# Layer 1: reading queries, keys and values back from DRAM chunk by chunk during the projection, masks in the norm and by row bands

## The chip, the cores and the metric

The kernel runs on 8 cores of one Trainium2 chip, in one program. Cores 0 to 3 (one die) work on image 0, cores 4 to 7 on image 1; each computes all tokens of its image up to layer 1's keys and values, and a quarter of them (12 of 48 rows) from there on. The metric is the device time of the slowest core, in microseconds (us). The cores exchange nothing.

## What is computed

Two "metaformer" layers on an image of 256 channels and 48 x 48 tokens, each an attention and a mixture of eight experts with residuals. The change is in layer 1's attention, which sums over boxes instead of a softmax. Cut to what matters:

```python
q = sigmoid(einsum('bchw,oc->bohw', x, Wq))      # x after a norm over channels
k = sigmoid(einsum('bchw,oc->bohw', x, Wk))
v = v / max(norm(v over the 32 channels of a head), 1e-12)
for w in (1, 2, 4):                              # boxes of 48, 24, 12 rows and columns
    wkv = box(integral(k x v)); wk = box(integral(k))
    outs.append((q . wkv) / (q . wk + 1e-6))     # per head, 8 heads of 32 channels
out = Wout @ concat(outs) + bout
```

## The kernel before, in words

Layer 1 starts with `layer_norm` (line 133), which writes the normed tokens as two float16 parts, xh and xl. Its SP program fetches four constants (`fetch`, line 172) and waits for them. Each stage is a block: all engines meet at its end, and SP clears the semaphores of the stage before (line 93) ahead of its first DMA.

`project` (line 326) makes queries, keys and values in six chunks of 384 tokens (`NCH` = 6, `CH` = 384, eight image rows each). Queries are made for the two chunks only that hold the core's own 576 tokens (`OWN.n`). TensorE multiplies in float16 parts, ScalarE applies the sigmoid (line 429) and writes the high half (`hi_ready`, line 431), VectorE writes the low half (`lo_ready`, line 455) and normalises the values (`v_ready`, line 472). POOL places the keys in k_spread for the denominator (line 484). The buffers hi, lo and v_tok have two halves, used by turns. SP stores high half, low half and values of each chunk to DRAM (lines 496, 498 and 503), each when it is ready, and at the end waits for all stores (line 506).

`window_attention` (line 999) then reads them back. Heads are worked in two groups of four. For a group, qs holds queries as 124 rows: high, high, low (3 x 32 channels) and 28 rows of guides, one for each of 12 rows and 16 columns; ks holds keys as high, low, high and 28 rows of penalties, so that the same matmul adds minus 64 for each query outside the box, which the following max with 0 turns into nothing. A phase is one (window, block of 16 columns) of a group; there are nine per group, 18 in all, in the order of `PHASES` (line 996). In a phase each step takes one tile of 128 keys: 4 bands of 4 image rows by 8 columns. TensorE does 16 score matmuls of 32 keys x 192 queries (line 1102), ScalarE (even steps, line 1160) or VectorE (odd, line 1181) takes the maximum with 0 into kept, and TensorE does 8 value matmuls (line 1116), three steps behind the scores. There are 15, 12 and 6 steps in the outer phases of windows 0, 1 and 2, and 18, 18 and 8 in their middle ones: 110 for a group and 220 in all. Phase p uses ks[p % 2]; masks of phase p are loaded when the scores of phase p - 2 are done, keys once per buffer and group. Phase 9 begins group 1. POOL builds the denominator meanwhile (lines 1194 to 1218), and TensorE sums it over heads ahead of phase 16 (`head_sums`, line 1126).

All loads of attention are issued by SP, in this order, so that what comes late in it stands behind all that precedes it:

```python
load_penalties(0)
load_queries(0)
load_keys(0, 0)
load_values(0)
load_penalties(1)
load_keys(0, 1)
load_queries(1)
load_values(1)
```

A mask is 504 KB and reads all 2304 keys' columns in one DMA (line 1063), the keys of a buffer are three DMAs of 576 KB (line 1059), the queries three of 144 KB (line 1053) and guides of 126 KB (line 1054), the values of a group 12 of 96 KB, one for each band (line 1070). TensorE waits for queries, keys and masks ahead of a phase's first score, and for all values of a group ahead of its first value matmul.

Of the kernel before, what the change touches and what calls it, by code (L numbers as in the profile page):

```python
# [132 lines left out]
def layer_norm(core, src, hi, lo, norm_const, eps_tile, span=WHOLE, whole=None, add_back=False, again=None, fetch=(), weights=()):  # L133
# [12 lines left out]
    with ExitStack() as ctx:  # L146
# [179 lines left out]
def project(core, xh, xl, wqk, wv, qk_dram, v_dram, v_cm, sigmoid, gates=None):  # L326
# [16 lines left out]
    with ExitStack() as ctx:  # L343
# [19 lines left out]
        k_placed = core.sem("k_placed")  # L363
# [113 lines left out]
        def _(pool):  # L477
            if sigmoid:
                _, k_spread, row_valid = gates
# [9 lines left out]
        def _(sp):  # L489
            for i in range(NCH // 2):  # L490
                for b in range(2):
                    c = 2 * i + b
                    chunk = ds(c * CH, CH)
                    first = tiles_of(c)[0]
                    sp.wait_ge(hi_ready, tiles_before(c + 1))
                    sp.dma_start(qk_dram[0, first * P:, chunk].rearrange("(m p) t -> p m t", p=P), hi[:, b, first:]).then_inc(hi_stored[b], 16)
                    sp.wait_ge(lo_ready, tiles_before(c + 1))
                    sp.dma_start(qk_dram[1, first * P:, chunk].rearrange("(m p) t -> p m t", p=P), lo[:, b, first:]).then_inc(lo_stored[b], 16)
                    if sigmoid:
                        sp.wait_ge(v_ready, c + 1)  # L500
                    else:
                        sp.wait_ge(vt_taken, 2 * c + 2)
                    sp.dma_start(v_dram[chunk, :].rearrange("(t p) c -> p t c", p=P), v_tok[:, b]).then_inc(v_stored[b], 16)
# [492 lines left out]
PHASES = [(0, 0), (2, 0), (1, 0), (0, 1), (2, 1), (1, 1), (2, 2), (1, 2), (0, 2)]  # L996


def window_attention(core, qk_dram, v_dram, penalties, guides, k_spread, q_gate, ones, head_sum, o_cm, rden):
# [12 lines left out]
    phases = [(g, w, block) for g in range(GROUPS) for w, block in PHASES]  # L1012
# [7 lines left out]
    with ExitStack() as ctx:  # L1020
        qs = [core.sb(ctx, "qs", [3 * HD + GUIDES, QUAD, OWN.n], F16) for _ in range(GROUPS)]
        ks = [core.sb(ctx, "ks", [3 * HD + GUIDES, QUAD, N], F16) for _ in range(2)]
        vs = [core.sb(ctx, "vs", [P, KT, P]) for _ in range(GROUPS)]
# [10 lines left out]
        boxed, cleared, rden_cleared, multiplied = (core.sem(n) for n in ("boxed", "cleared", "rden_cleared", "multiplied"))  # L1034
        ks_in, penalties_in = ([core.sem(n) for _ in range(2)] for n in ("ks_in", "penalties_in"))
        qs_in, vs_in = ([core.sem(n) for _ in range(GROUPS)] for n in ("qs_in", "vs_in"))
        block_ = ctx.enter_context(core.block())

        def band_of(row, quarter):

            return ((TILE_TOP + row * TILE_ROWS) // BAND + quarter) % BANDS

# [6 lines left out]
        def _(sp):  # L1049
            def load_queries(g):  # L1050
                for part, half in enumerate((0, 0, 1)):
                    rows = qk_dram[half, g * P:(g + 1) * P, 0:OWN.n].rearrange("(h r) t -> r h t", h=QUAD)
                    sp.dma_start(qs[g][part * HD:(part + 1) * HD], rows).then_inc(qs_in[g], 16)
                sp.dma_start(qs[g][3 * HD:], guides.unsqueeze(1).broadcast_to([GUIDES, QUAD, OWN.n])).then_inc(qs_in[g], 16)

# [1157 lines left out]
```

## Time and profile before

| | us |
|---|---|
| median of 3 runs (lowest, highest) | 1624.65 (1617.97, 1625.21) |
| the profiled execution | 1626.6 |
| its span on the slowest core, core 7 | 1624.8 |
| spans of the eight cores | 1582.4 to 1624.8 |
| TensorE busy in the span | 1318.4 |
| VectorE busy | 932.1 |
| ScalarE busy | 834.6 |
| POOL busy | 687.3 |

The profile is one execution, on its slowest core; times in it count from the span's start. "PE" is TensorE, "PEld" its weight loads, "DVE" VectorE, "ACT" ScalarE, "POOL" GpSimd, "SPq" the queue on which SP issues DMAs. `L1102` is line 1102 of the kernel. `ks<-qk_scratch` names what is written and what is read. The arrow in brackets names what ended an idle time; "issue" is a wait for nothing that the profile shows. The granted clock is a share of full speed. All times of rows are of core 7.

### The profile page before, as it was taken

Reading aid. Unit: us, or ns where it says so; the run is one execution under the profiler, and the core shown is the slowest. Engines: PE = TensorE matmul, PEld = TensorE weight load, DVE = VectorE, ACT = ScalarE, POOL = GpSimd, SP = SyncE. Lnnn points to the kernel's source line nnn. Section 1 sums busy time; section 2 is a strip of 40 time slices with the busy share of each in tenths; the row PEclk is TensorE's granted clock in tenths of the full one; section 3 lists DMA queues with packets and bytes.
Section 4 is the critical chain, followed back from the end, with each engine's and each line's share of the span. In section 5 each row is a group of like instructions: output and inputs, shape, how many; then the busy total and the mean of one; then the engine's idle time right before and its main releaser. Section 6 shows DMA issues by size and latency. Waiting matters only on the chain. (4 is left out here: it accounts for less than half of the span.)

```text
span 1624.8 us, 50572 instructions; the slowest of 8 cores (1582.4 to 1624.8 us)
## 1 busy us (share of the span) xinstructions
PE 1318.4 (81%) x22415; PEld 982.9 (60%) x22415; DVE 932.1 (57%) x1624; ACT 834.6 (51%) x1332; POOL 687.3 (42%) x507
## 2 busy tenths in 40 slices
PE   4868999999999999966227999999547359788788
PEld 3524666767666666635016888888435248686556
DVE  4457878878888878336013444444147526455458
ACT  3313878888788887814004556555106325454234
POOL 3042357666556676732700000000543599700144
PEclk9967999999999999985558999999768779999969
DMA  3366131132132122001724666665222492521021
GB/s 108 117 176 208 46 103 60 60 101 75 60 94 81 60 85 86 29 0 50 275 81 165 209 247 233 228 253 195 77 62 82 123 180 55 120 70 36 1 80 41
DMA packets 90562, 179.22 MB, mean 110 GB/s; under 512 B 9112, under 2 KB 73224, under 8 KB 84840
## 3 DMA queue, kind: packets, MB, share of 16 engines
q1 hardware_dynamic: 83288, 114.12, 24.6%
q0 software_dynamic: 7056, 61.87, 10.7%
q8 instruction: 176, 2.88, 0.7%
q14 instruction: 42, 0.34, 0.1%
HBM read 128.16 MB, written 47.78 MB: 108 GB/s over the span
## 5 line engine op out<-in xcount | busy, mean ns | idle before, releaser
L880 DVE TENSOR_REDUCE part_max<-m_ps 128x1 f32<-128x512 f32 (+1 forms) x720 | 422.9, 630 | 98.3 <-PE m_ps L707 94.9
L853 ACT ACTIVATE prob<-s_ps 128x1024 f32<-128x1024 f32 x324 | 329.0, 1023 | 97.3 <-PE s_ps L726 94.6
L707 PE MATMUL m_ps<-ks,qs 96*32 96x512 f16 (+1 forms) x2880 | 264.8, 372 | 16.3 <-DMA ks<-qk_scratch 12.6
L960 POOL TENSOR_TENSOR prob<-prob 128x1024 f32<-128x1024 f32 x72 | 171.2, 2377 | 224.0 <-ACT prob L853 224.0
L726 PE MATMUL s_ps<-qs,ks 128*32 128x256 f16 x5184 | 218.4, 274 | 12.3 <-ACT prob L853 6.3
L738 PE MATMUL acc_ps<-prob,vs 128*32 128x256 f32 x2592 | 217.8, 381 | 4.9 <-ACT taken_sb L791 3.1
L726 PEld LDWEIGHTS s_ps<-qs,ks 128*32 128x32 f16 x5184 | 157.7, 97 | 72.9 <-ACT prob L853 14.4
L1102 PE MATMUL s_ps<-qs,ks 124*32 124x192 f16 x3520 | 134.7, 255 | 55.0 <-DMA ks<-qk_scratch 28.0
L1181 DVE TENSOR_SCALAR kept<-s_ps 128x768 f32<-128x768 f32 x110 | 105.2, 957 | 107.8 <-PE s_ps L1102 107.8
L1653 ACT ACTIVATE h<-h_ps,tile_bias 128x256 f32<-128x256 f32 x200 | 92.0, 460 | 130.6 <-PE h_ps L130 130.5
L1160 ACT ACTIVATE kept<-s_ps 128x768 f32<-128x768 f32 x110 | 89.3, 812 | 131.7 <-PE s_ps L1102 131.7
L1102 PEld LDWEIGHTS s_ps<-qs,ks 124*32 124x32 f16 x3520 | 110.3, 100 | 69.3 <-issue 56.7
L1573 POOL DMA_INDIRECT w<-w_scratch,w_row x25 | 23.5, 939 | 286.8 <-PE y_ps L1633 256.6
L1116 PE MATMUL acc_ps<-kept,vs 128*32 128x192 f32 x1760 | 132.6, 338 | 8.1 <-issue 5.0
L707 PEld LDWEIGHTS m_ps<-ks,qs 96*32 96x32 f16 x2880 | 98.0, 97 | 59.4 <-DVE part_max L880 28.0
L1682 DVE TENSOR_TENSOR hl<-h,hh 128x256 f16<-128x256 f32 x200 | 85.0, 425 | 79.0 <-ACT hh L1658 79.0
L738 PEld LDWEIGHTS acc_ps<-prob,vs 128*32 128x32 f32 x2592 | 90.5, 109 | 58.4 <-ACT taken_sb L791 10.2
L745 PE MATMUL acc_ps<-prob,ones 128*32 128x256 f32 x1440 | 120.2, 379 | 0.0
L128 PE MATMUL h_ps<-x,w 128*128 128x256 f16 x400 | 109.9, 275 | 0.0
L129 PE MATMUL h_ps<-x,w 128*128 128x256 f16 x400 | 109.9, 275 | 0.0
L130 PE MATMUL h_ps<-x,w 128*128 128x256 f16 x400 | 109.8, 275 | 0.0
L1631 PE MATMUL y_ps<-w,hh 128*128 128x256 f16 x400 | 109.0, 273 | 0.0
(263 smaller groups left out, 2621.5 us busy)
## 6 DMA issues: line engine op xcount, KB each, us to landing
raw<-in_L_ffn_W SPq DMA_DIRECT2D x24, 1024.0 KB, 9.0
w_scratch<-parts SPq DMA_DIRECT2D x16, 1024.0 KB, 5.0
ks<-in_penalties SPq DMA_DIRECT2D x18, 504.0 KB
ks<-qk_scratch SPq DMA_DIRECT2D x12, 576.0 KB, 10.5
x_sorted<-zero SPq DMA_DIRECT2D x5, 1280.0 KB, 12.5
rows<-x_sorted SPq DMA_DIRECT2D x25, 256.0 KB, 10.2
y_sorted<-y SPq DMA_DIRECT2D x25, 256.0 KB, 4.3
v_scratch<-v_tok SPq DMA_DIRECT2D x12, 384.0 KB, 2.6
```

The costliest lines, as they stand in the source:

```text
L128: pe.matmul(out, w_hi, x_hi, start=first, stop=False)
L129: pe.matmul(out, w_hi, x_lo, start=False, stop=False)
L130: return pe.matmul(out, w_lo, x_hi, start=False, stop=last)
L707: mm = pe.matmul(m_ps[quarter * HD:(quarter + 1) * HD, n % BANKS, 0:size], qs[unit % Q_RING][0:3 * HD, h, first:first + HD], ks[unit // Q_ ...
L726: mm = pe.matmul(s_ps[i % 2][quarter * HD:(quarter + 1) * HD, h], ks[unit // Q_UNITS][:, h, first:first + HD], qs[unit % Q_RING][:, h], st ...
L738: mm = pe.matmul(acc_ps[h * HD:(h + 1) * HD, 0:QB], vs[unit // Q_UNITS][:, kt, h * HD:(h + 1) * HD], prob[:, i % PROBS, h], start=kt == 0, ...
L745: mm = pe.matmul(acc_ps[h * HD:(h + 1) * HD, QB:2 * QB], ones[:], prob[:, i % PROBS, h], start=False, stop=False)
L853: act.activation(prob[:, i % PROBS], s_ps[i % 2][:], ACT.Exp, scale=SCALE).then_inc(weighed, 1)
L880: dve.tensor_reduce(part_max[:, b, h * Q_TILES + tile, run:run + 1], m_ps[:, n % BANKS, 0:KEY_RUNS[run][1]], AX.X, ALU.max).then_inc(item_ ...
L960: pool.tensor_tensor(prob2[:, pair % 2], prob[:, i % PROBS], prob[:, (i + 1) % PROBS], ALU.add).then_inc(paired, 1)
L1102: mm = pe.matmul(out.rearrange("p (b t) -> p b t", b=OWN_ROWS // BAND), ks[p % 2][:, h, key:key + CELL], queries_of(qs[g][:, h], block), s ...
L1116: mm = pe.matmul(acc_ps[h * HD:(h + 1) * HD, p % 2, 0:QUERIES], vs[g][:, row * CELLS + col, h * HD:(h + 1) * HD], kept[:, n % KEPT, h], st ...
```

## The change

Queries' rows of both groups, the keys of group 0 (first buffer) and the values of group 0 are read back in `project`, each chunk's when the next chunk's stores have been issued, the last one's at the end; the projection ends when these loads have landed. The guides of both qs and the masks of the first two phases are fetched in the norm, behind its four constants. Attention starts with keys of group 0 for the second buffer and values of group 1. Masks are loaded for the bands that a phase uses: all twelve for windows 0 and 1 (one DMA), and eight for window 2 (two DMAs). The order of phases changes, for each group on its own. The SBUF tensors qs, ks and vs are allocated ahead of the norm. The work of TensorE, ScalarE, VectorE and POOL stays as it is.

```diff
@@ layer_norm
-                sp.dma_start(buffer[:], source).then_inc(fetched, 16)
+                sp.dma_start(buffer if isinstance(buffer, bass.AP) else buffer[:], source).then_inc(fetched, 16)
@@ project, SP
+            def load_heads(target, part, half, row, c, size):
+                span = slice(c * CH, c * CH + size)
+                sp.dma_start(target[part * HD:(part + 1) * HD, :, span],
+                             qk_dram[half, row:row + P, span].rearrange("(h r) t -> r h t", h=QUAD)).then_inc(spread, 16)
+
+            def spread_chunk(c):
+                b = c % 2
+                sp.wait_ge(hi_stored[b], 16 * (c // 2 + 1))
+                sp.wait_ge(lo_stored[b], 16 * (c // 2 + 1))
+                own = min(OWN.n - c * CH, CH)
+                if own > 0:
+                    for g, target in enumerate(gates[3]):
+                        for part, half in enumerate((0, 0, 1)):
+                            load_heads(target, part, half, g * P, c, own)
+                for part, half in enumerate((0, 1, 0)):
+                    load_heads(gates[4], part, half, C, c, CH)
+                sp.wait_ge(v_stored[b], 16 * (c // 2 + 1))
+                for band in range(c * CH // BAND_TOKENS, (c + 1) * CH // BAND_TOKENS):
+                    load_band(sp, gates[5], v_dram, 0, band).then_inc(spread, 16)
+
+            for c in range(NCH):
...
+                sp.dma_start(v_dram[chunk, :].rearrange("(t p) c -> p t c", p=P), v_tok[:, b]).then_inc(v_stored[b], 16)
+                if sigmoid and c:
+                    spread_chunk(c - 1)
+            if sigmoid:
+                spread_chunk(NCH - 1)
+                sp.wait_ge(spread, 16 * (2 * 6 + NCH * (3 + CH // BAND_TOKENS)))
...
+def load_band(sp, target, v_dram, g, band):
+    row, quarter = divmod((band - TILE_TOP // BAND) % BANDS, P // CELL)
+    return sp.dma_start(target[quarter * CELL:(quarter + 1) * CELL, row * CELLS:(row + 1) * CELLS],
+                        v_dram[band * BAND_TOKENS:(band + 1) * BAND_TOKENS, g * P:(g + 1) * P].rearrange("(j p) c -> p j c", p=CELL))
@@ window_attention
-PHASES = [(0, 0), (2, 0), (1, 0), (0, 1), (2, 1), (1, 1), (2, 2), (1, 2), (0, 2)]
+PHASES = ([(0, 0), (1, 0), (2, 0), (2, 2), (2, 1), (1, 1), (1, 2), (0, 2), (0, 1)],
+          [(0, 1), (0, 0), (0, 2), (1, 0), (1, 1), (1, 2), (2, 0), (2, 2), (2, 1)])
...
+        def penalty_runs(p):
+            rows = {row for row, _ in window_tiles(*phases[p][1:])}
+            bands = sorted(band_of(row, quarter) for row in rows for quarter in range(QUAD))
+            starts = [band for band in bands if band - 1 not in bands]
+            ends = [band + 1 for band in bands if band + 1 not in bands]
+            return [slice(start * BAND_TOKENS, end * BAND_TOKENS) for start, end in zip(starts, ends)]
...
             def load_penalties(p):
                 _, w, block = phases[p]
-                sp.dma_start(ks[p % 2][3 * HD:], penalties[w * BLOCKS + block].unsqueeze(1).broadcast_to([GUIDES, QUAD, N])
-                             ).then_inc(penalties_in[p % 2], 16)
+                for run in penalty_runs(p):
+                    size = run.stop - run.start
+                    sp.dma_start(ks[p % 2][3 * HD:, :, run], penalties[w * BLOCKS + block, :, run].unsqueeze(1).broadcast_to(
+                        [GUIDES, QUAD, size])).then_inc(penalties_in[p % 2], 16)
...
-            load_penalties(0)
-            load_queries(0)
-            load_keys(0, 0)
-            load_values(0)
-            load_penalties(1)
             load_keys(0, 1)
-            load_queries(1)
-            load_values(1)
+            for band in range(BANDS):
+                load_band(sp, vs[1], v_dram, 1, band).then_inc(vs_in, 16)
@@ metaformer
+                qs = [core.sb(windows, "qs", [3 * HD + GUIDES, QUAD, OWN.n], F16) for _ in range(GROUPS)]
+                ks = [core.sb(windows, "ks", [3 * HD + GUIDES, QUAD, N], F16) for _ in range(2)]
+                vs = [core.sb(windows, "vs", [P, KT, P]) for _ in range(GROUPS)]
...
+                        *((q[3 * HD:], ins["guides"].unsqueeze(1).broadcast_to([GUIDES, QUAD, OWN.n])) for q in qs),
+                        *((k[3 * HD:], ins["penalties"][PHASES[0][p][0] * BLOCKS + PHASES[0][p][1]].unsqueeze(1).broadcast_to([GUIDES, QUAD, N]))
+                          for p, k in enumerate(ks))))
```

## Rows read from the trace of the kernel before

**Rows 1.** Timeline, end of projection and start of attention: start us, duration us, engine, line, operation.

```profile
1286.36 0.36 SPq L503 DMA_DIRECT2D v_scratch<-v_tok  x1
1289.36 0.58 POOL L1221 MEMSET rden<- 128x576 f32 x1 [7.37 <-POOLq L88]
...
1290.56 0.36 SPq L1063 DMA_DIRECT2D ks<-in_penalties  x1
...
1292.85 1.35 SPq L1059 DMA_DIRECT2D ks<-qk_scratch  x3
...
1294.24 12.17 SPq L1070 DMA_DIRECT2D vs<-v_scratch  x12
...
1306.37 1.95 PE L1102 MATMUL s_ps<-qs,ks 124*32 124x192 f16 x44 [27.99 <-DMA ks<-qk_scratch]
```

**Rows 2.** Stretches: length, each engine's busy us (instructions), TensorE's granted clock, DMA share, GB/s.

```profile
1218.00:1222.00 4.00, 3.64 (x23) 2.50 (x22) 3.74 (x7) 2.34 (x5) 1.95 (x2) 0.85 0.69 270
1222.00:1226.00 4.00, 4.00 (x29) 3.24 (x27) 4.00 (x8) 2.95 (x6) 1.60 (x1) 1.00 0.01 2
1262.00:1290.00 28.00, 11.63 (x77) 7.60 (x74) 19.75 (x31) 14.34 (x22) 11.72 (x20) 0.77 0.31 99
1290.00:1306.40 16.40, 0.03 (x4) 0.06 (x8) 0.00 (x0) 0.00 (x0) 16.16 (x4) 0.50 0.94 194
1306.40:1330.00 23.60, 15.91 (x411) 13.75 (x415) 7.73 (x9) 7.22 (x9) 22.82 (x11) 0.75 1.10 206
```

**Rows 3.** TensorE's waits, 1270 to 1520: us in total, times, longest.

```profile
PE s_ps L1102 <- DMA ks<-qk_scratch: 28.0, 1, 28.0
PE s_ps L1102 <- issue: 23.0, 8, 5.6
PE acc_ps L1116 <- issue: 5.0, 8, 1.1
PE acc_ps L1116 <- DMA vs<-v_scratch: 3.0, 1, 3.0
...
PE s_ps L1102 <- DMA ks<-in_penalties: 1.8, 3, 1.0
...
PE acc_ps L1126 <- ACT o_cm L1149: 1.2, 1, 1.2
```

**Rows 4.** TensorE's timeline in attention; in brackets the idle time before, and its end.

```profile
1321.52 0.32 PE L1102 MATMUL s_ps<-qs,ks 124*32 124x192 f16 x3 [3.99 <-issue]
...
1322.14 0.97 PE L1102 MATMUL s_ps<-qs,ks 124*32 124x192 f16 x16
...
1336.07 0.67 PE L1102 MATMUL s_ps<-qs,ks 124*32 124x192 f16 x12 [4.45 <-issue]
...
1345.14 0.52 PE L1102 MATMUL s_ps<-qs,ks 124*32 124x192 f16 x16
1345.47 0.52 PE L1116 MATMUL acc_ps<-kept,vs 128*32 128x192 f32 x8
...
1406.22 0.83 PE L1102 MATMUL s_ps<-qs,ks 124*32 124x192 f16 x14 [5.61 <-issue]
```

**Rows 5.** DMA queues of the whole execution: packets, MB, share of the 16 DMA engines.

```profile
q8 instruction: 176, 2.88, 0.7%
```

**Rows 6.** SP's waits from the norm to the end of the projection.

```profile
SPq L503 <- DVE v_tok L472: 26.7, 6, 4.7
SPq L496 <- ACT qk_hi L431: 14.6, 6, 5.8
```

**Rows 7.** Timeline of SP and TensorE in attention: value loads of group 1; two masks, first use.

```profile
1310.27 17.23 SPq L1070 DMA_DIRECT2D vs<-v_scratch  x12
...
1377.66 4.37 SPq L1063 DMA_DIRECT2D ks<-in_penalties  x2
...
1382.42 0.51 PE L1102 MATMUL s_ps<-qs,ks 124*32 124x192 f16 x16 [0.41 <-DMA ks<-in_penalties]
```

**Rows 8.** TensorE's timeline, first matmul of layer 1's projection.

```profile
1235.43 0.32 PE L128 MATMUL qk_ps<-xh,wqk 128*128 128x384 f16 x1 [3.18 <-PEq L88]
```

More of the change, by code:

```diff
@@ L478, in _ @@
             if sigmoid:
[L479 removed]
+                k_spread, row_valid = gates[1:3]
                 for c in range(NCH):
@@ L489, in _ @@
         def _(sp):
[L490 to L503, printed above, removed]
+            def load_heads(target, part, half, row, c, size):
+                span = slice(c * CH, c * CH + size)
+                sp.dma_start(target[part * HD:(part + 1) * HD, :, span],
+                             qk_dram[half, row:row + P, span].rearrange("(h r) t -> r h t", h=QUAD)).then_inc(spread, 16)
@@ new lines, in _ @@
+            for c in range(NCH):
+                b, chunk = c % 2, ds(c * CH, CH)
+                first = tiles_of(c)[0]
+                sp.wait_ge(hi_ready, tiles_before(c + 1))
+                sp.dma_start(qk_dram[0, first * P:, chunk].rearrange("(m p) t -> p m t", p=P), hi[:, b, first:]).then_inc(hi_stored[b], 16)
+                sp.wait_ge(lo_ready, tiles_before(c + 1))
+                sp.dma_start(qk_dram[1, first * P:, chunk].rearrange("(m p) t -> p m t", p=P), lo[:, b, first:]).then_inc(lo_stored[b], 16)
+                if sigmoid:
+                    sp.wait_ge(v_ready, c + 1)
+                else:
+                    sp.wait_ge(vt_taken, 2 * c + 2)
+                sp.dma_start(v_dram[chunk, :].rearrange("(t p) c -> p t c", p=P), v_tok[:, b]).then_inc(v_stored[b], 16)
+                if sigmoid and c:
+                    spread_chunk(c - 1)
@@ L993, in window_tiles, with window_attention @@
     return [(r, c) for r in sorted(rows) for c in sorted(cols)]
-PHASES = [(0, 0), (2, 0), (1, 0), (0, 1), (2, 1), (1, 1), (2, 2), (1, 2), (0, 2)]
-def window_attention(core, qk_dram, v_dram, penalties, guides, k_spread, q_gate, ones, head_sum, o_cm, rden):
+PHASES = ([(0, 0), (1, 0), (2, 0), (2, 2), (2, 1), (1, 1), (1, 2), (0, 2), (0, 1)],
+          [(0, 1), (0, 0), (0, 2), (1, 0), (1, 1), (1, 2), (2, 0), (2, 2), (2, 1)])
+def window_attention(core, qk_dram, v_dram, qs, ks, vs, penalties, k_spread, q_gate, ones, head_sum, o_cm, rden):
     nc = core.nc
@@ L1011, in window_attention @@
     GROUPS = HEADS // QUAD
-    phases = [(g, w, block) for g in range(GROUPS) for w, block in PHASES]
+    phases = [(g, w, block) for g in range(GROUPS) for w, block in PHASES[g]]
     plan = [(p, tile) for p, (_, w, block) in enumerate(phases) for tile in window_tiles(w, block)]
@@ L1034, in window_attention @@
         boxed, cleared, rden_cleared, multiplied = (core.sem(n) for n in ("boxed", "cleared", "rden_cleared", "multiplied"))
+        vs_in = core.sem("vs_in")
         ks_in, penalties_in = ([core.sem(n) for _ in range(2)] for n in ("ks_in", "penalties_in"))
-        qs_in, vs_in = ([core.sem(n) for _ in range(GROUPS)] for n in ("qs_in", "vs_in"))
         block_ = ctx.enter_context(core.block())
@@ L1041, in band_of, with penalties_by @@
             return ((TILE_TOP + row * TILE_ROWS) // BAND + quarter) % BANDS
+        def penalty_runs(p):
[4 more added lines that the diff above has]
+            return [slice(start * BAND_TOKENS, end * BAND_TOKENS) for start, end in zip(starts, ends)]
+        def penalties_by(p):
+            return sum(len(penalty_runs(q)) for q in range(p % 2 + 2, p + 1, 2))
         def queries_of(tokens, block):
@@ L1049, in _ @@
         def _(sp):
[L1050 to L1054, printed above, removed]
             def load_keys(g, b):
@@ L2080, in metaformer @@
                     layer_norm(core, x_cm, xh, xl, norm_const, eps6, fetch=(
[L2081 removed]
+                        (spread_valid, ins["spread_valid"]), (head_sum, ins["head_sum"]), (w_out, ins["w_out"]), (spread, ins["head_spread"]),
+                        *((q[3 * HD:], ins["guides"].unsqueeze(1).broadcast_to([GUIDES, QUAD, OWN.n])) for q in qs),
+                        *((k[3 * HD:], ins["penalties"][PHASES[0][p][0] * BLOCKS + PHASES[0][p][1]].unsqueeze(1).broadcast_to([GUIDES, QUAD, N]))
+                          for p, k in enumerate(ks))))
                     core.end_phase()
[L2083 removed]
+                    project(core, xh, xl, wqk1, wv1, qk_dram, v_dram, None, sigmoid=True, gates=(q_gate, k_spread, spread_valid, qs, ks[0], vs[0]))
                     core.end_phase()
[L2085 removed]
+                window_attention(core, qk_dram, v_dram, qs, ks, vs, ins["penalties"], k_spread, q_gate, ones32, head_sum, o_cm, rden)
                 core.end_phase()
```

25 lines of the change are left out of this document (8 added, 17 removed).

## The prediction

> **What bounds the kernel now.** The place to look is one seam of layer 1: the end of its projection and the start of window attention. I read the timeline there first [rows 1]. The reader is to see that the last store of values is issued at 1286.36, that POOL runs again after the phase boundary at 1289.36, that SP then issues penalties, queries, guides and keys and, from 1294.24, values, and that TensorE's first score comes only at 1306.37, after 28.0 us of idleness put down to the keys' transfer. Nothing else holds it. Then the stretches [rows 2]: from 1290 to 1306.4 the DMA engines are 0.94 busy at 194 GB/s with TensorE empty and its clock at 0.50 (1.2 GHz); from 1306.4 to 1330 they are full at 206 GB/s, and the clock averages 0.75. During the projection they are 0.31 busy. So loads that could run in a half idle stretch are queued behind a boundary.
>
> Next, who makes TensorE wait in attention [rows 3]: 28.0 for the first keys, 3.0 for the first values, 1.8 for penalties, and another 28.0 (23.0 and 5.0) for nothing that the profile shows. These last are the interesting ones. In the timeline [rows 4] such a pause comes in the middle of a step: three of 16 score matmuls are left over after 3.99 us, twelve after 4.45 us, fourteen after 5.61 us. No semaphore sits inside a step. The long ones (four, one more of about 5 us when the second keys buffer of group 1 is loaded) all fall in a heavy load. The profile has a DMA queue for instructions, 176 packets and 2.88 MB [rows 5], so I read them as instruction blocks that arrive late behind data. After each, a block of 16 score matmuls takes 0.97 us instead of 0.52: the clock has fallen to the lower level while TensorE stood still, and it stays there for some three steps. A step (16 score and 8 value matmuls) takes 2 x 0.33 = 0.66 us at the upper level, and I count the same again, 0.66, as the loss of a slow one.
>
> **The change, part by part.** *Loads moved into the projection.* Chunk by chunk SP issues three key loads (18 in all), two value bands (12) and, for chunks 0 and 1, six query loads each (12): 42 DMAs of 48 or 96 KB. SP waits 26.7 us for values and 14.6 for the high halves in the projection [rows 6], 41.3 us over six chunks. A key load costs SP 1.35/3 = 0.45 us where the queue is not full [rows 1]: 42 x 0.45 = 19 us, inside 41.3. If the queue were full, twelve value loads took 12.17 us [rows 1] or 17.23 us [rows 7], 1.0 to 1.44 each: 43 to 60 us. I take 0.45, as the projection's queue is 0.31 busy; per later chunk the read back adds 295 KB of keys and 197 KB of values, 0.49 MB or 2.4 us at 206 GB/s. SP's stores stand behind these loads; what waits for a store is ScalarE, VectorE (their buffers two chunks later, 14 us off) so a store late by 2 us costs nothing. If that cover is gone the price is in the rival below.
>
> *The tail.* Only chunks 4 and 5 are read back after the last store (chunk 4 because the loop issues a chunk's loads behind the next chunk's stores): ten loads, 4.2 us of issue from 1286.7, and with the store 393 + 2 x 492 KB = 1.38 MB, 6.7 us at 206 GB/s. They end near 1293.5 and I allow 1.5 us for the last landing: 1295. Now POOL runs 3.0 us after the store's issue, of which I give 0.7 to the boundary itself. The engines then start 0.7 to 1 us after 1295: first score at 1296, against 1306.37. **Gain 10.4.** Bounds: 17 if the tail cost nothing (start at 1289.4), 2 if ten loads cost 1.44 each (1301.1 + 3).
>
> *First values.* They are in place with the barrier: the 3.0 us go. **Gain 3.0**, bounds 0 and 3.
>
> *First phases.* The burst behind the start shrinks from penalties, keys, queries and values twice over (7.9 MB, 1290.6 to beyond 1330) to keys for the other buffer and group 1's values, 1.77 + 1.18 MB, 14.3 us at 206 GB/s: 1297 to 1311. The pauses of 3.99 and 4.45 us fell at steps 10 and 20. Step 10 will still be in the burst, step 20 not: one pause and its three slow steps go, 4.45 + 3 x 0.66 = 6.4. Against it, values that run without the 3.0 us gap run in the clock's lower level, 2.3 steps x 0.66 = 1.5, and I leave 1.0 for a short pause near step 15. **Gain 3.9**, bounds -1 (both pauses stay) and 10 (neither). Keys for phase 1 are issued by 1298.3 and, first in the queue, land near 1307.5; step 15 comes at 1310 to 1315. No wait, at most 2.
>
> *Masks.* A full mask takes from 1377.66 to 1382.42, 4.8 us, from issue to the score that waited, and its cover was a phase of six steps, 6 x 0.66 = 4.0 us [rows 4, 7]. In all 1.8 us were lost so. The smallest window now reads two thirds (bands 10, 11, 0 to 5, in two DMAs): 1 us less to move and 0.3 more to issue, 4.1 us. The new orders have short phases side by side but full masks always behind 8 steps (5.3 us) or more. **Gain 1.8**, bounds 0 and 1.8; the next thing late by 0.1 or 0.2 is a small mask, three times.
>
> *Norm.* Two masks and two copies of the guides, 1.29 MB, stand behind the constants. The DMA engines are empty from 1222 [rows 2] and projection begins at 1235.43 [rows 8]: 6.3 us more ends at 1228.5, six us early. **Nothing**; bounds 0 and -5, a late instruction block as in rows 4, since every engine runs code there.
>
> *The second group.* Keys and masks of phases 9 and 10 are loaded as now (2.3 MB, 11 us) behind 18 steps (11.9 us) instead of 15. The two pauses of over 5 us stay: nothing. *POOL* starts its sums some 6 us later. The denominator's matmuls that need them wait for ScalarE's o_cm at the end of attention, not for POOL [rows 3], so POOL has long been done: nothing. These matmuls now have 14 steps (9 us) behind them instead of 27, enough for 24 matmuls and four VectorE instructions: nothing, bound -1.2, the wait of rows 3 a second time.
>
> Sum: 10.4 + 3.0 + 3.9 + 1.8 = 19.1. The profiled execution took 1626.6 us (span 1624.8 and 1.8 around it): 1607.5. The runs' median is 2 us lower, 1624.65: **1605.6**, called 1606.
>
> **The pages on the two doubtful points.** The Trainium skill, Runtime: NRT & Kernel Launch, Instruction fetch mechanics, says that an engine's sequencer fetches its next block while it executes the present one, and that the cost of crossing a block is mostly hidden. By that rule a late block would not be 4 to 5.6 us long and the pauses of rows 4 would have a cause that does not move with the burst: that is the second case below. The Trainium skill, Perfetto Trace Analysis, DMA Optimizations, says that DMAs under 2 KB carry significant overhead for each transfer; it speaks against this change, which cuts rows of 4.6 KB into 768 B.
>
> **The rivals.** *The pauses stay.* If they belong to the program and not to the load, the first phases bring nothing and their slow steps stay: 10.4 + 3.0 + 1.8 = 15.2, 1609.5. For: pauses without any burst exist too (short ones). Against: the four longest all fall in a load at full rate. *They go altogether,* the shorter burst hitting no block: 10.4 + 3.0 + 10 + 1.8 = 25.2, 1599.5. *They move:* blocks now come late in the norm and in the projection, up to 8 us of the gain: 11, 1613.6. For: twelve heavy transfers more beside five running engines. Against: the norm already has a stretch at 270 GB/s [rows 2] and no engine pauses there. *Small pieces make SP the bound.* A load issued into a projection whose queue fills up costs 1.44 us or more; 42 of them above 41.3 us of waits delay the stores, then ScalarE and VectorE. This is the mechanism that ends on the other side: the loss is 42x - 41.3, and against 19 it decides at x = 1.44 us, the value of rows 7 just. With x from 1.3 to 1.6 the result lies within 8 us of now; at 2.0 it is 43 - 19 = 24 slower, 1648. Against it: in rows 1 and 7 the loads stood behind 2 to 3 MB, here behind half a megabyte, and 768 B stores of this very stretch leave the engines 0.69 idle. *The change does not do what it says* only in this: chunks 4 and 5 are not hidden, which is in the sum.
>
> **How the numbers follow.** The sum's case 0.55 (its own range 1600 to 1612); pauses stay 0.13; pauses gone 0.10; pauses moved 0.08; SP bound but within the noise 0.09; SP bound and slower 0.05. Faster by over 0.5% (8.1 us, about what a measurement of this kernel can tell) holds for the first four, 0.86; same 0.09; slower 0.05. The range takes the first four cases with their bounds: 1597 to 1617; it leaves out the last two and a little of each end.
>
> **What would show it.** In the timeline: the first score 7 to 9 us behind the last store instead of 20, no wait for first values, one long pause in the first 20 steps instead of two. In SP's timeline: key loads of 0.4 to 0.5 us in the projection, chunks still 7.2 us apart; chunks further apart, or stores late by more than a few us, prove the SP case. In the list of waits: penalties under 0.6 us in all, the two pauses of over 5 us in the middle still there. The prediction is wrong if the projection grows, or if the attention's length after its first score does not shrink by 5 us or more.

## The result and the profile after

Before and after ran on the same chip, five times each: 1625.21 us (1617.97 to 1634.73) and **1610.73 us** (1597.57 to 1672.77), ratio 0.9854 with a 95% interval of 0.9806 to 0.9901. At 1625.21 that is 23.7 us less, between 16 and 32. One execution of each kernel was profiled; the one of after took 1597.57 us with a span of 1595.7, the fastest of its five. Executions in which one die lags at a lower clock stand outside the ratios, which leaves 1597.57 and 1606.77 of the five of after; in the profiled one of e2 below cores 6 and 7 stood at 0.88, so its row in the table is long and e2 is read on cores 0 to 3.

The slowest core was 7 before and 0 after, and the cores enter layer 1 at different times. So stages are compared as means over all eight cores of a profiled execution. I worked these lengths out from the starts and ends that each trace has; "pauses" are TensorE's idle times put down to "issue", and "low clock" is the time that TensorE works at the 1.2 GHz level, 2 x (1 - granted clock) x length without its idle times over 0.15 us. Half of it is lost: attention less all such idle times and less that half is 156.3 to 157.1 us in every kernel but e2.

```text
                      last value store   attention,    norm to     pauses in   waits for  low
                      to first score     first to last last score  attention   masks      clock
before                     20.46           203.81       298.95       26.8        2.35     22.1
after                       8.41           195.20       277.94       27.5        0.04     19.1
e1  masks alone            18.21           198.40       291.15       27.0        0        17.7
e2  masks as before         8.16           197.92       281.18       23.6        1.32     28.9
e3  no keys of group 1      8.43           180.05       262.11       16.5        0.04      9.8
e4  those in 768 B rows     8.45           187.00       269.67       16.9        4.05     15.1
e5  read-back earlier       6.31           195.23       274.91       26.6        0        20.7
e6  both buffers early      7.84           186.75       270.40       20.8        0        14.6
e7  e6 and e4               7.86           181.53       264.24       17.9        0.09      9.1
e8  masks not in norm      15.90           192.72       282.23       25.1        0.04     17.9
e9  read-back alone        15.94           195.39       285.88       23.9        2.19     18.7
e10 e7, masks 768 B         8.03           171.09       255.96        7.4        0.51      8.4
e11 e5, all keys 768 B      6.02           183.95       263.96       16.9        0.15     10.8
e12 e11, masks 768 B        5.99           174.29       255.18        7.8        0.69      9.4
```

From the first value store to the last took 38.29 us in both kernels, the tail behind attention 116.4 and 116.8. Of the 21.0 us from the norm to the last score, 12.05 came at the seam, 8.6 in attention and 0.35 ahead of the first store. The stretch ahead of the first store takes 33.4 to 39.6 us on single cores of either kernel, so a mean of eight can differ by a microsecond between two executions, and with it the column "norm to last score".

The seam, in the timeline of after (core 0), for [rows 1]:

```profile
1278.09 0.36 SPq L521 DMA_DIRECT2D v_scratch<-v_tok  x1
1278.55 1.55 SPq L492 DMA_DIRECT2D ks<-qk_scratch  x3
1280.15 0.91 SPq L535 DMA_DIRECT2D vs<-v_scratch  x2
1281.16 1.33 SPq L492 DMA_DIRECT2D ks<-qk_scratch  x3
1282.54 0.91 SPq L535 DMA_DIRECT2D vs<-v_scratch  x2
...
1287.64 0.58 POOL L1247 MEMSET rden<- 128x576 f32 x1 [13.92 <-POOLq L88]
1287.68 2.75 PE L1127 MATMUL s_ps<-qs,ks 124*32 124x192 f16 x64 [17.58 <-PEq L88]
1288.92 1.25 SPq L1093 DMA_DIRECT2D ks<-qk_scratch  x3
1290.19 0.88 PE L1142 MATMUL acc_ps<-kept,vs 128*32 128x192 f32 x8
1290.21 10.40 SPq L535 DMA_DIRECT2D vs<-v_scratch  x12
...
1297.33 0.26 PE L1127 MATMUL s_ps<-qs,ks 124*32 124x192 f16 x2 [1.85 <-issue]
...
1305.74 0.35 PE L1142 MATMUL acc_ps<-kept,vs 128*32 128x192 f32 x1 [4.53 <-issue]
...
1376.83 0.82 PE L1127 MATMUL s_ps<-qs,ks 124*32 124x192 f16 x14 [5.88 <-issue]
```

The ten loads behind the last store are issued by 1283.45, and POOL and TensorE pass the boundary together at 1287.6, 9.6 us behind the store on this core. The first values' matmuls follow the first scores without a wait for data. The pauses are still there: 1.85, 4.53 and, at the keys of group 1, 5.88 us.

TensorE's waits in after, 1255 to 1481, for [rows 3]; the boundary is now the wait for "PEq L88", where the 28.0 for keys stood:

```profile
PE s_ps L1127 <- issue: 18.7, 10, 5.9
PE s_ps L1127 <- PEq L88: 17.6, 1, 17.6
PE acc_ps L1142 <- issue: 7.1, 5, 4.5
...
PE acc_ps L1152 <- ACT o_cm L1175: 0.6, 1, 0.6
PE s_ps L1127 <- DMA ks<-in_penalties: 0.3, 1, 0.3
```

SP's waits in after, 1195 to 1289, for [rows 6]: 14.6 us are left of 26.7 for the values and 8.6 of 14.6 for the high halves. That is 18 us less, near the 19 forecast for the issue of 42 loads. The masks' landing in the norm is waited for through 11.1 us.

```profile
SPq L521 <- DVE v_tok L472: 14.6, 5, 4.6
SPq L88 <- DMA ks<-in_penalties: 11.1, 1, 11.1
SPq L514 <- ACT qk_hi L431: 8.6, 2, 5.3
SPq L88 <- DMA vs<-v_scratch: 3.6, 1, 3.6
```

Stretches of after, for [rows 2]: in the projection the DMA engines' share is 0.69 (it was 0.31); between projection and attention TensorE stands at the lower level, and the first 24 us of attention have a mean clock of 0.83 (0.75 before).

```profile
1262.00:1283.00 21.00, 6.36 (x50) 4.59 (x48) 13.19 (x21) 9.34 (x14) 5.99 (x10) 0.82 0.69 196
...
1284.00:1287.00 3.00, 0.00 (x0) 0.00 (x0) 0.00 (x0) 0.00 (x0) 0.00 (x0) 0.50 0.72 135
...
1288.00:1312.00 24.00, 17.62 (x502) 16.07 (x494) 9.58 (x10) 8.77 (x12) 23.69 (x6) 0.83 0.74 140
```

The instruction queue carries what it carried [rows 5]:

```profile
q8 instruction: 176, 2.88, 0.8%
```

### The profile page after: what moved, and what is told of

Same layout as the page of the kernel before. It is cut to its first block and busy times, and to the rows that moved or that the text cites. A ratio compares the mean times of both kernels' runs of the same rounds, so it can differ in the third digit from the quotient of the medians.

```text
span 1595.7 us, 50579 instructions; the slowest of 8 cores (1560.3 to 1595.7 us)
## 1 busy us (share of the span) xinstructions
PE 1313.5 (82%) x22415; PEld 986.1 (62%) x22415; DVE 933.0 (58%) x1624; ACT 834.2 (52%) x1332; POOL 687.9 (43%) x507
## 3 DMA queue, kind: packets, MB, share of 16 engines
q0 software_dynamic: 7056, 61.87, 10.4%
## 5 line engine op out<-in xcount | busy, mean ns | idle before, releaser
L737 PE MATMUL m_ps<-ks,qs 96*32 96x512 f16 (+1 forms) x2880 | 265.6, 372 | 16.8 <-DMA ks<-qk_scratch 12.9
L756 PEld LDWEIGHTS s_ps<-qs,ks 128*32 128x32 f16 x5184 | 157.9, 97 | 71.8 <-ACT prob L883 14.6
L1127 PE MATMUL s_ps<-qs,ks 124*32 124x192 f16 x3520 | 138.9, 253 | 38.0 <-issue 18.7
L1127 PEld LDWEIGHTS s_ps<-qs,ks 124*32 124x32 f16 x3520 | 116.6, 99 | 46.7 <-issue 40.9
L1142 PE MATMUL acc_ps<-kept,vs 128*32 128x192 f32 x1760 | 136.5, 336 | 7.3 <-issue 7.1
L1659 PE MATMUL y_ps<-w,hl 128*128 128x256 f16 x400 | 109.0, 273 | 0.0
```

Source lines behind the costliest of these rows:

```text
L737: mm = pe.matmul(m_ps[quarter * HD:(quarter + 1) * HD, n % BANKS, 0:size], qs[unit % Q_RING][0:3 * HD, h, first:first + HD], ks[unit // Q_ ...
L756: mm = pe.matmul(s_ps[i % 2][quarter * HD:(quarter + 1) * HD, h], ks[unit // Q_UNITS][:, h, first:first + HD], qs[unit % Q_RING][:, h], st ...
L1127: mm = pe.matmul(out.rearrange("p (b t) -> p b t", b=OWN_ROWS // BAND), ks[p % 2][:, h, key:key + CELL], queries_of(qs[g][:, h], block), s ...
L1142: mm = pe.matmul(acc_ps[h * HD:(h + 1) * HD, p % 2, 0:QUERIES], vs[g][:, row * CELLS + col, h * HD:(h + 1) * HD], kept[:, n % KEPT, h], st ...
```

## The experiments

All edits are made to the changed kernel. "Early pauses" are those in the first 35 us of attention: 8.6 us before, 6.4 after. The "group 1 pauses" are those from 80 to 125 us, when group 1's keys are loaded: 11.7 and 11.9.

**e1, the mask part alone.** The read-back goes back behind the boundary; orders, bands and the norm's fetch stay.

```diff
-                if sigmoid and c:
-                    spread_chunk(c - 1)
-            if sigmoid:
-                spread_chunk(NCH - 1)
-                sp.wait_ge(spread, ...)
...
+            load_queries(0)
+            load_keys(0, 0)
+            for band in range(BANDS):
+                load_band(sp, vs[0], v_dram, 0, band).then_inc(vs_first, 16)
             load_keys(0, 1)
+            load_queries(1)
```

> The changed kernel with the read-back undone: queries, keys and values of group 0 are loaded at the start of attention again; masks and guides stay in the norm, bands and order stay new. My theory (the read-back is worth about 15 us of the change: start, first values, early pauses): the first score comes about 17 us behind the last store instead of 8.4 (3 us less than the 20.5 before, as 0.63 MB of mask and guides are out of the burst), the wait of 3 us for the first values is back, the early pauses are 9 us again instead of 6; some 14 us slower than the changed kernel, 6 to 8 us faster than the kernel before. Rival (the masks and the order of phases carry it): the kernel stays within 4 us of the changed one.

The two executions that count took 1619.93 and 1623.8 us, those of the kernel before on that chip 1622.4 to 1639.91. TensorE's waits on core 4:

```profile
PE s_ps L1132 <- DMA ks<-qk_scratch: 26.6, 1, 26.6
PE acc_ps L1146 <- issue: 13.8, 6, 6.3
PE s_ps L1132 <- issue: 13.7, 9, 5.3
PE acc_ps L1146 <- DMA vs<-v_scratch: 3.2, 1, 3.2
```

The waits for first keys and values return, the masks' do not. Norm to last score is 7.8 us under before. The early pauses came out at 5.9 us, not the 9 expected, although all of the burst but masks and guides is back: how long the burst lasts does not set them.

**e2, the orders and bands of before,** with read-back and norm fetch new.

```diff
-PHASES = ([(0, 0), (1, 0), (2, 0), (2, 2), ...
+PHASES = ([(0, 0), (2, 0), (1, 0), (0, 1), (2, 1), (1, 1), (2, 2), (1, 2), (0, 2)],) * 2
...
-            return [slice(start * BAND_TOKENS, end * BAND_TOKENS) for start, end in zip(starts, ends)]
+            return [slice(0, N)]
```

> The changed kernel with whole masks and the old order of phases in both groups; the read-back and the fetch in the norm stay. My theory: only waits for masks come back, 2.3 us on the mean of the cores, so attention from first to last score takes 197.5 us instead of 195.2, and the first score stays 8.4 us behind the last store. Rival (the order and the smaller loads also carry the 3 us of attention's gain that neither the first values nor the masks' waits explain): 200 us or more.

One execution of six counts, with 1604.29 us, too few to compare times. On cores 0 to 3 attention took 195.6 us against 195.1 in after. The mask waits came back (1.32 us in the mean of all cores) and shorter pauses paid for them. So the orders and bands bring next to nothing beside the two fetches in the norm, as far as these four cores show.

**e3, no key load for group 1:** group 1's scores use group 0's keys; 1.77 MB twice are left out.

```diff
-                if phases[p - 2][0] != g:
-                    load_keys(g, p % 2)
```

> The changed kernel without any load of group 1's keys; group 1 then multiplies with group 0's keys, so this part of the computation is changed, with the same instructions on TensorE. My theory (the long pauses of 5 to 6 us in the middle of attention are instruction blocks behind that load): both vanish or fall under 1 us, with their slow steps, and attention takes 180 to 184 us instead of 195.2. Rival (the pauses belong to the place in the program): they stay at 5 us and attention takes 195.

**e4, the same keys in pieces:** 18 DMAs with rows of 768 B in place of three with rows of 4,608 B.

```diff
-                    sp.dma_start(ks[b][part * HD:(part + 1) * HD], rows).then_inc(ks_in[b], 16)
+                    for piece in range(NCH if g else 1):
+                        at = slice(piece * CH, (piece + 1) * CH) if g else slice(0, N)
+                        sp.dma_start(ks[b][part * HD:(part + 1) * HD, :, at], rows[:, :, at]).then_inc(ks_in[b], 16)
```

> The changed kernel with each of group 1's key loads cut in six, rows of 768 B instead of 4608 B, 36 DMAs instead of 6. If an instruction block waits its turn behind a packet of long rows, the pauses of 5 to 6 us in the middle fall to 2 us or less, and attention takes 186 to 190 us. If it waits for the bytes in the queue, they stay at 5 to 6 us, and attention takes 195 us, or some us more, as 18 issues of 0.45 us or more stand ahead of a mask that 18 steps have to cover.

One run each, 1598.72 and 1599.8 us. Without the load attention shrinks by 15.2 us and the group 1 pauses from 11.9 to 3.8; the longest one left there is 2.6 us, where under 1 us was expected. With the same bytes in short rows the pauses fall as far, to 3.0, and attention shrinks by 8.2 though a mask now stands behind 18 key loads and is waited for through 4.05 us. SP's timeline on e4's core 0 shows the price, 10 us for 18 loads (after: 1.36 for three):

```profile
1326.52 10.03 SPq L1095 DMA_DIRECT2D ks<-qk_scratch  x18
1336.59 0.42 SPq L1101 DMA_DIRECT2D ks<-in_penalties  x1
```

TensorE's waits on the same core, with the wait for the late mask in the last line:

```profile
PE acc_ps L1144 <- issue: 8.7, 6, 4.8
PE s_ps L1129 <- issue: 6.5, 9, 1.6
...
PE s_ps L1129 <- DMA ks<-in_penalties: 3.2, 1, 3.2
```

The one long pause left, 4.8 us, is at the 15th step, where the rows in flight are still long. For the long rows, a stretch of after inside the load of group 1's keys, with the DMA engines full:

```profile
1366.00:1376.00 10.00, 4.95 (x178) 4.63 (x168) 4.13 (x5) 3.46 (x5) 9.84 (x3) 0.92 1.00 199
```

In e4, while the short rows of the same keys are issued, the DMA engines are not full:

```profile
1328.00:1336.00 8.00, 7.78 (x278) 7.24 (x268) 5.59 (x6) 4.83 (x7) 7.92 (x2) 1.00 0.66 167
```

**e5, each chunk's read-back a step earlier:** `spread_chunk(c - 1)` moves ahead of the wait for the chunk's values.

```diff
+                if sigmoid and c:
+                    spread_chunk(c - 1)
                 if sigmoid:
                     sp.wait_ge(v_ready, c + 1)
```

> The changed kernel with a chunk's read-back issued ahead of the wait for the next chunk's values instead of behind their store, so that only the last chunk's five loads follow the last store. My theory (the tail is the issue and transfer of ten loads): the first score comes 6.3 to 6.8 us behind the last store instead of 8.4, and nothing else moves; 1.6 to 2 us faster than the changed kernel. Rival (the tail is the landing of the last loads and the boundary alone): 8.0 us or more.

1605.42 and 1608.82 us. The seam is 2.1 us shorter (and as short in e11 and e12, which have the same edit), with chunks as far apart as before (38.28): five of the ten tail loads were on the path, and 2.1 us is what they cost.

**e6, both key buffers in the projection:** on top of e5 the loop also reads each chunk into `ks[1]`, and `load_keys(0, 1)` behind the boundary goes.

```diff
-                for part, half in enumerate((0, 1, 0)):
-                    load_heads(gates[4], part, half, C, c, CH)
+                for target in gates[4]:
+                    for part, half in enumerate((0, 1, 0)):
+                        load_heads(target, part, half, C, c, CH)
```

> As e5_early_issue, and the second keys buffer is also filled in the projection, by 18 more loads; attention starts with group 1's values alone. If the early pauses (6.4 us on the mean of the cores in the first 35 us of attention) come from packets of long rows, they fall to 2 or 3 us, as values have rows of 512 B, and attention takes 188 to 191 us instead of 195.2. If any full queue does it, they stay at 4 us or more. If 60 loads make SP the bound in the projection, its five chunks take more than 38.3 us from the first to the last value store; by the changed kernel's issue times I expect 38.3 to 40.

1597.11 us (one run). Early pauses fell from 6.4 to 0.7 us and attention by 8.5, with group 1's at 11.5. But the projection took 40.20 us between first and last store instead of 38.29: with 60 loads SP has little left to wait for, and the chunks move apart. SP's waits on core 1:

```profile
SPq L515 <- ACT qk_hi L431: 9.2, 2, 6.0
SPq L524 <- DVE v_tok L472: 4.7, 1, 4.7
```

**e7, e6 with e4's pieces,** and the mask issued ahead of the keys.

```diff
-                if phases[p - 2][0] != g:
-                    load_keys(g, p % 2)
                 load_penalties(p)
+                if phases[p - 2][0] != g:
+                    load_keys(g, p % 2)
```

> As e6_both_keys_early, and group 1's keys come in pieces with rows of 768 B behind the mask instead of ahead of it. My theory: the early pauses go as in e6_both_keys_early, the long ones in the middle as in e4_keys_in_pieces, and the 4 us of waits for masks that the pieces brought go too: attention takes 180 to 184 us, and the whole is 14 to 18 us faster than the changed kernel, 35 us faster than the kernel before (ratio 0.975 to 0.983). Rival (pauses and waits only move): attention takes 187 us or more.

1594.23 us (seven runs), ratio 0.9792 (0.975 to 0.9833). The mask wait of e4 is gone (0.09), but the group 1 pauses are 9.4 us, not 3.0.

**e8, nothing fetched in the norm:** the first two masks and the guides are loaded behind the boundary.

```diff
-                        *((q[3 * HD:], ins["guides"]...) for q in qs),
-                        *((k[3 * HD:], ins["penalties"]...) for p, k in enumerate(ks))))
...
+            load_extra(0)
+            load_extra(1)
             load_keys(0, 1)
```

> The changed kernel with the fetch in the norm undone: the guides and the masks of the first two phases are loaded at the start of attention, ahead of keys and values. My theory: the first score waits for a mask and guides of 0.63 MB, 3.1 us at 206 GB/s and 2 us for the landing and SP's later start, 13 to 14 us behind the last store instead of 8.4; the norm does not become shorter, since the fetch is hidden there. Rival: the norm to the first value store becomes shorter by 1 us or more, as the fetch costs time there.

1604.78 and 1615.24 us, the first of them counted. The seam is 7.5 us longer than in after, attention 2.5 shorter, norm to last score 4.3 longer. Of the seam's 12.05 us, 4.6 are left without the norm's fetch.

**e9, the read-back alone:** the edits of e2 and e8 together.

> The kernel before with the read-back in the projection alone: whole masks, the old order of phases, and masks and guides of the first two phases fetched at the start of attention. If the parts add up, the first score comes 15.9 us behind the last store as in e8_masks_fetched_in_attention, attention takes 195 to 198 us, and from the norm's first DMA to the last score it takes 285 to 289 us, 10 to 14 us less than before (299.0). If read-back and masks only help together, it takes 293 us or more.

1621.36 us (ten runs) against 1627.98, ratio 0.9978 (0.9954 to 1.0002). By the slowest core the read-back alone is hardly to be told from nothing, though norm to last score is 13.1 us shorter in the profiled execution and the eight cores' mean span was 10 us shorter over the runs. TensorE's waits on core 0 say what holds it up, a wait for the guides in the place of the one for keys:

```profile
PE s_ps L1136 <- DMA qs<-in_guides: 24.3, 1, 24.3
PE s_ps L1136 <- issue: 22.6, 11, 5.9
...
PE s_ps L1136 <- DMA ks<-in_penalties: 1.7, 2, 0.9
```

**e10, e7 with the masks in short rows too.**

```diff
-            return [slice(start * BAND_TOKENS, end * BAND_TOKENS) for start, end in zip(starts, ends)]
+            return [slice(at * BAND_TOKENS, (at + 2) * BAND_TOKENS) for start, end in zip(starts, ends) for at in range(start, end, 2)]
```

> As e7_both_keys_and_pieces, with the masks of attention in pieces of two bands, rows of 768 B, six DMAs for a whole mask. If the short pauses of 0.3 to 2.5 us also come from packets of long rows, the pauses of all kinds fall from 17.9 us to 10 us or less and attention takes 172 to 177 us instead of 181.5. If they come with any transfer or with none, they stay and attention takes 181 to 184 us.

**e11, e5 with all keys in 768 B rows,** one buffer in the projection, mask issued first, masks in long rows.

```diff
+                    for piece in range(NCH):
+                        at = slice(piece * CH, (piece + 1) * CH)
+                        sp.dma_start(ks[b][part * HD:(part + 1) * HD, :, at], rows[:, :, at]).then_inc(ks_in[b], 16)
```

> As e5_early_issue (the projection fills one keys buffer), with all key loads of attention in pieces of 768 B rows, behind the masks. My theory: the projection takes 38.3 us and the first score comes 6.3 us behind the last store, 3.5 us less than in e7_both_keys_and_pieces; the early pauses are 2 to 3 us instead of 0.8, so attention takes 183 to 185 us, and the whole is within 2 us of that kernel. Rival (the load at the start of attention costs what it cost in long rows): early pauses of 5 us or more, attention of 187 us or more.

e10: 1585.92 us (six runs), 0.9746 (0.9715 to 0.9777). e11: 1594.95 (six), 0.9778 (0.9742 to 0.9814). In e11 the early pauses are 0.9 us and the projection stays at 38.28, but group 1's are 8.5, near e7's: a mask in long rows is then in flight beside the keys. In e10, with masks short too, they are 4.9, all pauses of attention 7.4, and attention takes 171.1 us. Of these, 3.6 us in the mean are one wait of another kind, explained under e12. TensorE's waits on e10's core 3:

```profile
PE s_ps L1129 <- issue: 5.9, 7, 3.8
...
PE acc_ps L1144 <- issue: 1.0, 3, 0.6
PE s_ps L1129 <- DMA ks<-in_penalties: 1.0, 1, 1.0
```

**e12, e11 with e10's masks:** both edits shown above.

> As e11_one_buffer_all_in_pieces, with the masks of attention in pieces too. My theory (a pause is an instruction block behind long rows, and the second keys buffer only costs time in the projection): projection 38.3 us and first score 6.0 us behind the last store as there, attention 172 to 175 us as in e10_masks_in_pieces_too, 253 to 256 us from the norm's first DMA to the last score, a ratio of 0.970 to 0.976 against the kernel before. Rival (with all rows short the queue is busy longer and waits for masks or keys replace the pauses): attention of 178 us or more, with over 3 us of waits for data.

**1582.34 us** (six runs) against 1633.48 for the kernel before on that chip, ratio 0.9703 (0.9668 to 0.9738). It beats both kernels: its interval lies below that of the change, 0.9806 to 0.9901, though the two were timed on different chips. Norm to last score is 255.2 us against 277.9 after and 299.0 before. TensorE's waits on core 2:

```profile
PE s_ps L1129 <- PEq L88: 13.9, 1, 13.9
...
PE s_ps L1129 <- issue: 6.3, 9, 3.6
PE s_ps L1129 <- DMA ks<-qk_scratch: 2.7, 1, 2.7
PE acc_ps L1144 <- issue: 1.3, 3, 0.6
```

What is left is two waits for keys. SP takes some 10 us to issue those of phase 1, and 11.65 us, behind the masks, to issue those of group 1:

```profile
1359.87 11.65 SPq L1095 DMA_DIRECT2D ks<-qk_scratch  x18
1374.00 0.52 PE L1129 MATMUL s_ps<-qs,ks 124*32 124x192 f16 x16 [3.58 <-issue]
```

The profile puts the second one down to "issue", but on each core of e10 and e12 TensorE goes on 0.09 us after the last of the 18 loads has landed (1373.91 here), at the first score of group 1, where the program waits for these keys. In the mean it costs 3.7 us here, so of the 7.7 us of "pauses" 4.0 are left. With the 2.4 for phase 1 and 0.7 for masks, waits for data are 6.8 us: the rival's mechanism is there, at a smaller price than the pauses that went.

## Why the prediction was right, and where it was wrong

**The time.** Forecast 1606 us, measured 1610.7 in the median and 1597.6 in the profiled execution; forecast sum 19.1 us, measured from the norm to the last score 21.0. The mask part alone (e1) brings 7.8, the read-back alone (e9) 13.1, together 20.9, but this is no proof of two independent parts. At the seam they bring 2.3 and 4.5 alone, 12.05 together, as each alone leaves the other's loads in front of the first score; in attention they bring 5.4 and 8.4 alone and only 8.6 together. The two differences cancel. That the whole sum came out near 19.1 is in part luck too: the seam gave 1.7 more than forecast, the first phases 1.5 less.

**The tail and the start: forecast 10.4, measured 12.05.** Ten loads were issued in 4.9 us on core 0, not 4.2, and the boundary was passed 4.2 us after the last. SP was not the bound: a key load cost 0.44 to 0.76 us in the projection, far under 1.44, and the chunks kept their distance. e6 shows the rival's mechanism at a smaller size: 18 loads more, and the projection grows by 1.9 us. By e8 and e9 the start would have been only some 4.5 us earlier without the norm's fetch. The forecast counted the norm's fetch at its cost alone and did not say how much of the start hangs on it.

**First values: forecast 3.0, measured 3.2.** The wait (3.16 in the mean of before) is gone.

**Masks: forecast 1.8, measured 2.3.** The waits for them fell from 2.35 to 0.04. e2 shows that orders and bands alone are not worth this much: shorter pauses made up for the waits that came back.

**The norm: forecast nothing, measured nothing.** SP waited 11.1 us for masks and guides, yet the first value store comes 36.0 us after the norm's first DMA, 36.4 before; a difference under a microsecond could not be seen here.

**The second group's two pauses: forecast to stay; they stay,** 11.7 to 11.9 us. The denominator's wait went from 1.2 us [rows 3] to 0.6; the forecast was nothing.

**First phases: forecast 3.9, measured 2.4. Two terms of this step failed.** It was the sum of a pause that goes (4.45), its three slow steps (2.0), 1.5 lost because the values' matmuls run in the clock's lower level, and 1.0 for a new short pause. Measured, as means over the cores:

- *The pause, forecast 4.45 less 1.0: failed in the 1.0.* The pause at step 20 went as forecast (4.1 to 0.1 us) and the one at step 10 stayed (2.9 to 2.4). But the "short pause near step 15", sized at 1.0, grew from 1.4 to 3.8 us, with the load of keys and values now running there. Early pauses fell by 2.2 us, those from 35 to 80 us rose from 2.2 to 4.0, which the forecast had at nothing, so 0.3 was won in all. The rise from 35 to 80 us is only described: e1 has it too (4.3) and e2 does not (2.3), so it comes with the new orders and bands; which of the two was not tried.
- *The slow steps, forecast 2.0: right in kind.* From 25 to 85 us of attention TensorE's working time at the lower level fell from 3.6 to 0.4 us; half of 3.2 is 1.6.
- *The start in the lower level, forecast 1.5 lost: failed in its sign.* In the first 25 us it fell from 9.5 to 8.5 us, so 0.5 was won. On core 0 of after the slow stretch lasts from 1287.7 to about 1292.6, on core 7 of before it took 8.3 us. That the 3 us gap for the values made the difference lies near, but e1 has the gap and 7.5 us, so the cause stays open.

With 3.2 and 2.3 for values and masks that is 7.9 of attention's 8.6. Later in attention after has 1.0 us more pauses and 1.2 us more work at the lower level (0.6 lost), which leaves 6.3. TensorE's waits for VectorE and ScalarE fell by 1.6 us, to which the forecast gave nothing; 0.8 is held by no term.

**What the pauses are.** The forecast took them for instruction blocks that arrive late behind data, and expected a shorter burst to hit fewer. e1 speaks against the second half. The first half is shown by the traces in two ways. The places: counting TensorE's matmuls and weight loads in order, all 59 pauses over 1 us in attention on the eight cores of after, and all 52 of before, stand a whole multiple of 256 instructions apart, to within one. A step has 24 matmuls and 24 weight loads, so 256 instructions are 5.3 steps. Of the 27.5 us of pauses in after, 26.9 fall at such places. The packets: each of these 59 pauses ends 1.2 to 1.8 us after a packet of the instruction queue has ended. Such packets start 4.0 us apart in the median, but ahead of pauses over 2.5 us the last one starts 9.0 us behind its predecessor. On core 0 of after TensorE stops at 1370.95 and goes on at 1376.83 (the row with 5.88 above). The queues from 1366 to 1373.9, and in the second stretch, to 1377.5:

```profile
q1 hardware_dynamic: 371, 1.56, 98.7%
...
q1 hardware_dynamic: 164, 0.68, 97.1%
q8 instruction: 1, 0.02, 2.4%
```

Through 7.9 us of full data traffic no instruction packet starts; the first one starts at 1373.94, 3.0 us after TensorE has stopped.

What delays the packet is narrowed, not settled. With group 1's key load gone (e3) or the same bytes in 768 B rows (e4) the long pauses there go; without long rows at the start (e6) the early ones go (6.4 to 0.7). e7 and e11 keep only masks in long rows in attention and keep 9.4 and 8.5 us at group 1. With all rows short, the longest pause at a block's end is 0.9 us in e10 and 1.3 in e12, and all of them together take 3.1 and 3.4 us a core. But short rows come with slower issue: three loads became 18, over 10 us instead of 1.4, and the DMA engines' share in that load was 0.66 in e4 instead of 1.00. No run has short rows and full engines, so row length and full engines are not separated.

The Trainium skill, Runtime: NRT & Kernel Launch, Instruction fetch mechanics, says that code is fetched in blocks of 256 instructions; the spacing agrees. It also says that crossing a block is mostly hidden; here a crossing beside long rows cost up to 6.5 us. The rule's own case, pauses that do not move with the load, is refuted by e3. The Trainium skill, DMA: Bandwidth & Descriptors, Queues, rings and completion order, says that each DMA engine takes turns between queues by whole packets of about 9 to 17 descriptors. If a descriptor holds one row, that is 41 to 78 KB of 4,608 B rows, at 206/16 = 12.9 GB/s an estimate of 3.2 to 6.1 us until the instruction queue has its turn, and with 768 B rows 0.5 to 1.0 us. The traces agree in size, with 5.0 us more than the usual spacing ahead of the long pauses, and pauses of at most 0.9 to 1.3 us with all rows short. No run here shows how an engine takes its turns. The Trainium skill, Perfetto Trace Analysis, DMA Optimizations, spoke against short rows, with its overhead for each small transfer. What can be seen of an overhead is SP's 10 us for 18 loads; the fastest kernel here, e12, still has all its reads of keys and masks in attention in short rows.

## What to carry to other kernels

A pause inside a run of like instructions, at a fixed count of instructions and beside a heavy load, is code that comes late, and the packets of the instruction queue show it; try shorter rows in that load before moving it, and do so for every load in that stretch, as long as the slower issue does not become a wait of its own, like the 3.7 us of e12. Move a read-back into the stage that produces the data only as far as the issuing engine's idle time reaches (42 loads fitted here, 60 did not), and fetch with it whatever else the first instruction waits for: alone it brought a new wait for the guides.

## What was not expected of the hardware

A pause's price does not end with it: in e3 the pauses fell by 11.0 us against after and attention by 15.2, as TensorE's work at the lower level fell by 9.3 too, half of which is 4.7. Three key loads in 4,608 B rows cost SP 1.36 us, eighteen of 768 B rows 8.3 to 11.7 us, 0.46 to 0.65 each, and the DMA engines were at 0.95 and 1.00 with 193 and 199 GB/s in the long-row load before and after. A wait for data can stand in a profile as "issue": the 3.6 us for group 1's keys in e10 and e12 did, and only the landing times told it from late code. The norm up to the first value store takes some 33.5 to 34 us on some cores and 37 to 39.6 on others, before and after alike; the cause stays open.
